# Attention's Q/K parts, V bias, maxima and query stacks moved between engines in a macaron block

### Which function is being tuned?

```python
x = x + 0.5 * ffn(layernorm(x))      # 16 experts, top 2, one shared expert
x = x + attn(layernorm(x))
x = x + 0.5 * ffn(layernorm(x))

def attn(x):
    Q, K, V = (split_heads(x @ w.T + b) for w, b in ((q_w, q_b), (k_w, k_b), (v_w, v_b)))
    S = einsum('hid,hjd->hij', K, Q) * HEAD_DIM ** -0.5
    S = where(i < j, -inf, S - (i - j))      # causal, with a linear decay
    return merge_heads(softmax(S) @ V) @ o_w.T + o_b
```

### Which lines change?

- Q/K parts: the product stays in PSUM. ScalarE rounds it (with the bias) to the first part, TensorE subtracts that part in PSUM by a matmul with minus the identity, ScalarE rounds the rest to the second part, and so once more for the third. The products take four banks in turn instead of two.
- V: its bias, as three bf16 rows made by VectorE in the first FFN, goes into the product by a matmul with ones; ScalarE evicts two tiles at a time.
- The second half's parts and V products, and the last two Q/K products, stand between the score matmuls of the first four heads.
- The maxima are negated by GpSimd (three operations instead of two), and evicted after their transpose by ScalarE.
- GpSimd issues the query stacks' transfers, SyncE the key stacks'; group 2's stacks are loaded ahead of the later parts' stores. SyncE loads o_w, and GpSimd splits it and adds o's bias later, between its other work.

```diff
--- before.py
+++ after.py
...
-        v_bank = [4, 6, 5, 7] * 2
+        qk_bank = [2, 3, 4, 7]
+        v_bank = 6
...
+        def three_more(eng, to, xs, ws, ks, first=False):
+            terms = [(k, a, b) for k in ks for a, b in ((0, 0), (0, 1), (1, 0))]
+            for i, (k, a, b) in enumerate(terms):
+                mm = eng.matmul(to, xs(k, a), ws(k, b), start=first and i == 0, stop=i == len(terms) - 1,
+                                skip_group_check=True)
+            return mm
+        def stack_rows(op, g):
+            c, hg, row = g // 4, g % 4, 0
+            for a, n in ((0, 3), (1, 2), (2, 1)):
+                src = parts_d[op, hg // 2, c].rearrange("i (d h) t -> d i h t", d=HD)
+                src = src[:, :, hg % 2 * G:(hg % 2 + 1) * G, :].rearrange("d i h t -> d i (h t)")
+                src = src[:, a:a + 1, :].to_broadcast([HD, n, G * SEQ]) if op else src[:, 0:n, :]
+                yield (stk_q, stk_k)[op][g % 3][row:row + n * HD, :, :].rearrange("p h t -> p (h t)"), src
+                row += n * HD
...
                 def load_stacks(g):
-                    c, hg = g // 4, g % 4
-                    for it in (4 * c + hg // 2 * 2, 4 * c + hg // 2 * 2 + 1):
+                    for it in parts_of(g):
                         sp.wait_ge(s_pd[it], 16)
                     if g == 0:
                         sp.wait_ge(s_cmb, NT)
                     if g >= 3:
                         sp.wait_ge(s_st, 3 * G * (g - 2))
-                    for op, stk in ((1, stk_k), (0, stk_q)):
-                        row = 0
-                        for a, n in ((0, 3), (1, 2), (2, 1)):
-                            src = parts_d[op, hg // 2, c].rearrange("i (d h) t -> d i h t", d=HD)
-                            src = src[:, :, hg % 2 * G:(hg % 2 + 1) * G, :].rearrange("d i h t -> d i (h t)")
-                            src = src[:, a:a + 1, :].to_broadcast([HD, n, G * SEQ]) if op else src[:, 0:n, :]
-                            dst = stk[g % 3][row:row + n * HD, :, :].rearrange("p h t -> p (h t)")
-                            sp.dma_start(dst, src).then_inc(s_stk[g % 3], 16)
-                            row += n * HD
+                    for dst, src in stack_rows(1, g):
+                        sp.dma_start(dst, src).then_inc(s_stk[g % 3], 16)
...
-                for it in (2, 3, 4):
+                for it in (2, 3):
                     store_parts(it)
                 load_stacks(1)
                 sp.wait_ge(s_row, 2)
                 for i in range(3):
                     decay_rows(i)
-                for it in (5, 6, 7):
+                load_stacks(2)
+                for it in (4, 5, 6, 7):
                     store_parts(it)
                 store_maxima(0)
-                load_stacks(2)
                 store_maxima(1)
+                for it in range(3, 8):
+                    sp.wait_ge(s_pd[it], 16)
+                sp.dma_start(wo_raw[:], o_w).then_inc(s_wos, 16)
...
-            for it in range(8):
-                pool.wait_ge(s_pm, it + 1)
-                pool.tensor_tensor(part[it % 5][:, 2, :], pq[it % 2][:], part[it % 5][:, 1, :], ALU.subtract)\
-                    .then_inc(s_pl, 1)
-            for t in range(NT):
-                pool.tensor_tensor(res[:, t, :], res[:, t, :], ob[:], ALU.add).then_inc(s_resb, 1)
-            for it in range(3, 8):
-                pool.wait_ge(s_pd[it], 16)
-            raw = wo_raw[:]
-            pool.dma_start(raw, o_w).then_inc(s_wos, 16)
-            pool.wait_ge(s_wos, 16)
-            link(pool.tensor_copy(wo[0][:], raw))
-            pool.tensor_tensor(wo[1][:], raw, wo[0][:].bitcast(F32), ALU.subtract).then_inc(s_wo, 1)
+            def load_queries(g):
+                for it in parts_of(g):
+                    pool.wait_ge(s_pd[it], 16)
+                if g == 0:
+                    pool.wait_ge(s_cmb, NT)
+                if g >= 3:
+                    pool.wait_ge(s_st, 3 * G * (g - 2))
+                for dst, src in stack_rows(0, g):
+                    pool.dma_start(dst, src).then_inc(s_stq[g % 3], 16)
+            def negated(g):
+                if g >= 2:
+                    pool.wait_ge(s_mt, g - 1)
+                pool.wait_ge(s_max, QT * G * (g + 1))
+                pool.tensor_scalar(nmax[g % 2][:], mmax[g % 2][:], -1.0, None, ALU.mult)
+                link(pool.tensor_scalar(negm[g % 2][:, 0, :], mmax[g % 2][:], -1.0, None, ALU.mult))
+                pool.tensor_tensor(negm[g % 2][:, 1, :], nmax[g % 2][:], negm[g % 2][:, 0, :], ALU.subtract)\
+                    .then_inc(s_nm, 1)
+            def add_bias(tiles):
+                for t in tiles:
+                    pool.tensor_tensor(res[:, t, :], res[:, t, :], ob[:], ALU.add).then_inc(s_resb, 1)
+            for g in range(3):
+                load_queries(g)
+            negated(0)
+            negated(1)
+            for g in range(3, NG):
+                load_queries(g)
+                if g == 3:
+                    pool.wait_ge(s_wos, 16)
+                    link(pool.tensor_copy(wo[0][:], wo_raw[:]))
+                    pool.tensor_tensor(wo[1][:], wo_raw[:], wo[0][:].bitcast(F32), ALU.subtract).then_inc(s_wo, 1)
+                negated(g - 1)
+                if g in (4, 5):
+                    add_bias(range((g - 4) * NT // 2, (g - 3) * NT // 2))
+            negated(NG - 1)
...
+                act.activation(part[it % 5][:, 0, :], bank[qk_bank[it % 4]][:], ACT.Identity,
+                               bias=qkb[:, op, m:m + 1]).then_inc(s_ph, 1)
+            def part_middle(it):
+                m, op = it // 2 % 2, it % 2
+                act.wait_ge(s_lh, it + 1)
+                act.activation(part[it % 5][:, 1, :], bank[qk_bank[it % 4]][:], ACT.Identity,
+                               bias=qkb[:, op, m:m + 1]).then_inc(s_pm, 1)
+            def part_low(it):
+                m, op = it // 2 % 2, it % 2
+                act.wait_ge(s_lm, it + 1)
+                act.activation(part[it % 5][:, 2, :], bank[qk_bank[it % 4]][:], ACT.Identity,
+                               bias=qkb[:, op, m:m + 1]).then_inc(s_pl, 1)
+            def v_rows(r):
+                act.wait_ge(s_vp, r + 1)
+                to = V[:, 2 * r:2 * r + 2, 0:H * VW].rearrange("p t (h w) -> p t h w", w=VW)[:, :, :, 0:HD]
+                act.activation(to, bank[v_bank][:].rearrange("p (t h w) -> p t h w", t=2, w=HD), ACT.Copy)\
+                    .then_inc(s_v, 1)
+            def maxima_out(g):
+                act.wait_ge(s_mt, g + 1)
+                if g >= 2:
+                    act.wait_ge(s_mr[g % 2], 16 * (g // 2))
+                act.activation(mT[g % 2][:], bank[7][:].bitcast(BF16)[0:2 * G * QT, 0:P], ACT.Copy)\
+                    .then_inc(s_mts, 1)
             load_table(ACT.Sqrt)
             act.wait_ge(s_qkb, 1)
-            for r in range(3):
+            for r in range(2):
                 deviation(1, r)
-                if r < 2:
-                    turn_high(1, r)
-            def part_middle(it):
-                act.wait_ge(s_pr, it + 1)
-                act.activation(part[it % 5][:, 1, :], pq[it % 2][:], ACT.Copy).then_inc(s_pm, 1)
+                turn_high(1, r)
             part_high(0)
+            deviation(1, 2)
             part_high(1)
             part_middle(0)
+            part_middle(1)
+            part_low(0)
+            part_low(1)
             deviation(1, 3)
-            turn_high(1, 2)
             part_high(2)
-            part_middle(1)
             part_high(3)
             part_middle(2)
+            part_middle(3)
+            turn_high(1, 2)
+            part_low(2)
+            part_low(3)
+            act.wait_ge(s_vone, 1)
+            v_rows(0)
             turn_high(1, 3)
-            part_middle(3)
             part_high(4)
-            for it in range(5, 8):
-                part_high(it)
-                part_middle(it - 1)
+            v_rows(1)
+            part_high(5)
+            part_middle(4)
+            part_middle(5)
+            v_rows(2)
+            part_low(4)
+            part_low(5)
+            part_high(6)
+            part_high(7)
+            part_middle(6)
             part_middle(7)
+            v_rows(3)
+            part_low(6)
+            part_low(7)
             load_table(ACT.Exp)
+            maxima_out(0)
...
+                    if i == 0 and n % G == 2 and n < NH - G:
+                        maxima_out(n // G + 1)
...
-            def v_products(tiles):
-                for t in tiles:
-                    if t >= QT:
-                        pe.wait_ge(s_v, t - QT + 1)
-                    three(pe, bank[v_bank[t]][:, 0:D], rows(t), lambda k, b: wa[2][b][:, k, :], None)\
-                        .then_inc(s_vp, 1)
-            def qk_product(it):
+            def v_product(t):
+                r, to = t // 2, bank[v_bank][:]
+                if t % 2 == 0:
+                    if r:
+                        pe.wait_ge(s_v, r)
```

(179 more changed lines are left out.)

### What did one profiled run look like?

One profiled execution on the slowest core, in us unless ns is written; L12 is line 12 of the kernel. 1 busy time (PEld: TensorE's weight loads), 2 busy tenths in 40 slices (PEclk: granted clock), 3 DMA queues, 4 the chain that ended last, 5 costly groups with the idle time before them and its releaser, 6 DMA issues.

```text
span 354.7 us, 6503 instructions
## 1 busy us (share of the span) xinstructions
PE 265.3 (75%) x1891; PEld 196.2 (55%) x1891; DVE 255.5 (72%) x841; ACT 160.8 (45%) x411; POOL 137.2 (39%) x210
## 2 busy tenths in 40 slices
PE   1728628999953998689999999988449169999900
PEld 1528416999940586134444444557239149999800
DVE  8787594888865885987888888357585217888716
ACT  3566533566550263334666566673503015556400
POOL 6008770788871052740000000000027713888730
PEclk9956758999985699656999999999858758999965
DMA  7996927545207028662233330000003252545137
GB/s 236 412 363 195 314 89 233 185 150 171 85 3 230 8 91 263 165 154 55 57 73 91 91 90 3 3 0 3 0 15 107 89 177 78 168 149 166 32 98 257
DMA packets 30321, 45.65 MB, mean 129 GB/s; under 512 B 5902, under 2 KB 23484, under 8 KB 29903
## 3 DMA queue, kind: packets, MB, share of 16 engines
q1 hardware_dynamic: 25694, 36.25, 33.5%
q0 software_dynamic: 4592, 8.98, 7.4%
HBM read 27.99 MB, written 20.61 MB: 137 GB/s over the span
## 4 chain that ended last, share of the span: by engine, by line
PE 34%; DVE 22%; POOL 13%; issue 10%; DMA 10%; SPq 5%; ACT 5%; POOLq 0%; DVEq 0%; ACTq 0%
PE bank L304 18%; POOL results L531 6%; POOL slots_x L517 5%; DMA stk_q<-parts_d 5%; SPq L418 4%; DVE bank L1285 3%; PE bank L891 3%; DVE wl L1052 3%; DMA yg<-results 2%; PE bank L904 2%; PE bank L836 2%; PE bank L928 2%; DVE res L1207 2%; PE bank L738 2%; DVE xn L1067 2%
## 5 line engine op out<-in xcount | busy, mean ns | idle before, releaser
L531 POOL DMA_INDIRECT results<-ysb,yi x62 | 61.4, 991 | 26.3 <-DVE ysb L1188 12.8
L1285 DVE CUSTOM_DVE_ANT_0 bank<-bank,dec 128x512 f32<-128x512 f32 (+3 forms) x128 | 59.9, 513 | 13.1 <-PE bank L891 12.7
L711 ACT ACTIVATE ct<-bank 128x512 f32<-128x512 f32 (+1 forms) x96 | 46.0, 527 | 38.9 <-PE bank L908 38.3
L517 POOL DMA_INDIRECT slots_x<-xn,slot x32 | 34.9, 1092 | 34.9 <-DVE slot L1127 25.9
L891 PE MATMUL bank<-stk_q,stk_k 96*128 96x512 bf16 (+3 forms) x128 | 38.6, 343 | 8.2 <-DVE mmax L1285 4.1
L304 PE MATMUL bank<-wh,xT_h 128*128 x124 | 41.2, 332 | 1.4 <-DVE xT_l L1176 1.4
L628 ACT ACTIVATE xT_h<-bank 128x256 fp32r<-128x256 f32 x62 | 23.8, 385 | 36.9 <-PE bank L836 36.3
L509 POOL COPY xn<-to_row 128x4 int32<-128x4 int32 x8 | 3.3, 409 | 95.2 <-DVE xn L1067 95.1
L1149 DVE TENSOR_TENSOR hm<-sg,bank 128x128 f32<-128x128 f32 x78 | 22.4, 288 | 24.2 <-ACT sg L590 24.1
L590 ACT ACTIVATE sg<-bank 128x128 f32<-128x128 f32 x78 | 21.6, 277 | 39.5 <-PE bank L304 39.5
L1176 DVE TENSOR_TENSOR xT_l<-bank,xT_h 128x256 fp32r<-128x256 f32 x62 | 26.2, 425 | 17.1 <-ACT xT_h L628 17.1
(11 more groups left out here) (176 smaller groups left out, 691.0 us busy)
## 6 DMA issues: line engine op xcount, KB each, us to landing
xb<-slots_x SPq DMA_DIRECT2D x62, 128.5 KB
w_raw<-in_experts SPq DMA_DIRECT2D x17, 384.0 KB, 7.7
yg<-results SPq DMA_DIRECT2D x16, 256.0 KB, 4.7
slots_x<-zeros SPq DMA_DIRECT2D x2, 1285.0 KB, 12.0
parts_d<-part SPq DMA_DIRECT2D x6, 384.0 KB, 3.2
stk_k<-parts_d SPq DMA_DIRECT2D x8, 192.0 KB, 3.4
stk_q<-parts_d SPq DMA_DIRECT2D x8, 192.0 KB, 3.6
slots_x<-zeros SPq DMA_DIRECT2D x1, 1413.5 KB, 7.8
```

The source lines that it names most:

```text
L517: pool.indirect_dma_start(slots_x, where, xn[:, t, :], None)\
L531: pool.indirect_dma_start(results, where, ysb[c % RING][:], None, bounds_check=4 * N - 1, oob_is_err=False).then_inc(s_ys[c % RING], 16)
L711: act.activation(ct[n % 6][:, a:b], bank[2 + i][:, 0:b - a], ACT.Exp).then_inc(s_exp, 1)
L1285: dve.tensor_tensor_reduce(s_i, s_i, dec[:, SEQ - w:SEQ], 1.0, NEG, ALU.add, ALU.max, mmax[g % 2][:, n % G * QT + i:n % G * QT + i + 1])\
```

### How long did it take before?

| | |
|---|---|
| time, median of 3 | 355.39 us (353.17 to 355.82) |
| the profiled execution, its own time | 356.79 us |
| its span in the profile | 354.7 us |
| TensorE busy | 265.3 us (75%) |
| VectorE busy | 255.5 us (72%) |
| ScalarE busy | 160.8 us (45%) |
| GpSimd busy | 137.2 us (39%) |
| 128 score matmuls, L891 | 38.6 us |
| 128 maxima, L1285 | 59.9 us |
| 96 exponentials, L711 | 46.0 us |

### What was expected?

A serial chain to 153.7 us, half-clock TensorE to about 165 us, then TensorE and VectorE waiting on each other: 355.4 - 2.5 - 0.9 - 2.0 - 0.5 = 349.5 us, called 350.0 us, range 345.5 to 356.0.

### Did it help?

Slower: a run takes 0.94% more time than it did.

The changed kernel takes 358.11 us (median of 20 runs, 353.82 to 360.65) against 354.42 us before (20 runs, 350.68 to 356.63): a ratio of 1.0094, 95% interval [1.0059, 1.0129]. It is 0.9% slower.

A forecast was written before the change was run, and what follows sets the result against it.

The forecast's parts named there:

- Its base, 355.4 us: Time of the whole kernel before the change, from which the forecast gains were subtracted.
- The step that failed: Steady-state groups: three query issues of 0.59 us leave SyncE's chain, landing 3.31 us; 0.4 us a group, 2.0 us over five.
- The parts' chain: Up to the first transposed scores: first pair of parts ready about 1.4 us earlier, ScalarE becoming the limit there.
- first transposed scores at 151.2 us: End of the serial chain from Q/K parts through stack loads and first maxima: 2.5 us earlier than 153.7 us.
- ScalarE's queue end at 147 us: Parts stage: ScalarE, with about 6 us more work and four V evictions, ends near 147 us and limits there.
- the gain foreseen (2.5 and 0.9 us): Start of attention: 2.5 us from earlier first transposed scores, 0.9 us off group 2's start.
- half a microsecond for a longer stretch at full clock: TensorE, busier before 150 us, stays at full clock a little longer: 0.5 us gained.
- The other side: GpSimd's transfers land late, its negation holds TensorE 0.8 us in seven groups: 358 us; slower by over 1%: 0.11.

### Why was the prediction wrong?

The prediction said 350.0 us (345.5 to 356.0), faster; the kernel takes 358.11 us, 0.9% slower. Its base, 355.4 us, was a median of three; over 20 runs it is 354.42. The main cause of the loss is the query loads on a second queue, which the prediction had booked as a gain. The profiles show 1.7 us of the 3.7 us in the groups that wait for these loads; the rest they do not place (the profiled execution of the changed kernel was 1.6 us faster than its median).

- **Loads on two queues.** The step that failed: it took three issues of 0.59 us out of the chain of six and kept the landing at 3.31 us, for 0.4 us a group. The issues did go, but what they had covered was time in which the data moved: in both kernels the first data packet starts 1.4 us after the first issue and the data take 4 to 5 us from there. Before, the DMA engines paused between the transfers (busy shares of 1.13, 0.46 and 1.04 in three successive microseconds); in the changed kernel they are full (0.87, 0.98, 0.97), and the load is no shorter. With keys and queries in flight together on SyncE's and GpSimd's queues the last landing takes 5.0 to 5.4 us, and a load takes 6.8 to 7.0 us from first issue to first use (173.79 to 180.75 us) against 6.4 before (175.24 to 181.69). The four groups from the start of group 3 to the start of group 7 take 41.72 us instead of 40.05, a loss of 0.4 us a group where a gain of 0.4 us was forecast. Moved alone into the kernel before, the second queue makes it 1.05% slower (359.19 us, ratio 1.0105 [1.0056, 1.0155]), with TensorE's instruction fetches outside the ends of the loads, as before. Taken back out of the changed kernel it brings 358.11 to 356.09 us (1.0050 [1.0015, 1.0086]), and with 108 instructions that do nothing in both kernels, which move the fetches, 358.43 us (1.0122 [1.0068, 1.0176]) to 353.92 us (1.0000 [0.9964, 1.0036]); a part of that last gap can be a fetch that fell into one load of the slower one. A second queue other than GpSimd's was not tried, so whether any second queue does this is not shown. The Trainium skill says in DMA: Bandwidth & Descriptors, section "Issuing engines are not separate DMA queues", that DMAs issued by sync and GpSimd run on the same 16 engines and that a second issuer saves only issue time. The traces agree, and show more: packets that took 2.7 to 3.3 us of the 16 engines on one queue took 3.4 to 3.8 us on two.

- **A cause the prediction didn't have: instruction fetches.** The change gives TensorE 20 more matmuls with their loads and one more wait. Its 16 KB fetches (17 packets, 0.28 MB on the page of the profile) so start 1.3 to 1.4 us ahead of the last landings of groups 4 and 7, where they had started 1.1 to 1.6 us behind them. With all loads on one queue they start 2.3 to 2.7 us ahead; the last landing then goes from 3.3 to between 4.1 and 4.5 us, TensorE idles 1.3 to 1.8 us, and behind group 4's landing it is at 1.2 GHz for 3.4 us. 41 instructions that do nothing bring the same late landings into the kernel before; its time alone does not decide (355.83 us, 1.0034 [0.9992, 1.0077]). With queries back on SyncE, moving the fetches by 108 such instructions takes the kernel from 356.09 us (1.0050 [1.0015, 1.0086]) to 353.92 us (1.0000 [0.9964, 1.0036]), two intervals that overlap; with only the parts' change, from 357.54 us (1.0078 [1.0041, 1.0115]) to 354.13 us (0.9998 [0.9959, 1.0038]), which is clear. In the changed kernel as it is the fetches add nothing that shows: groups 4 and 7, whose loads end under a fetch, start 10.47 and 10.57 us after the group ahead of them, groups 3 and 5, whose loads meet none, 10.52 and 10.27 us. So the split queue is the main cause, and the fetch lies hidden under it. The 108 instructions gain nothing there either (358.43 us), but they moved a fetch into the load of group 5, so that run is no test without fetches. The Trainium skill, Runtime: NRT & Kernel Launch, section "Instruction fetch mechanics", says that instructions are refilled in blocks of 16 KiB by a DMA queue of their own and that this is mostly hidden. The size and the separate queue agree with the traces; from the loads beside it the fetch isn't hidden, as the landings of 4.1 to 4.5 us show.

- **The parts' chain.** The prediction had the first parts ready 1.4 us earlier, and so they were: the first stack load starts at 130.59 us instead of 131.95 (131.35 in the second profile). It had the first transposed scores at 151.2 us, 2.5 us earlier. They came at 155.86 us, 2.2 us later. It had ScalarE's queue end at 147 us; it ended at 151.61, because TensorE's order makes the parts wait for V products and scores, and the scores of head 4 wait 1.38 us for the last part. The size was wrong, and so was what it is worth: group 3 starts 59.6 us behind the gather of the first FFN, as in a second profile of the kernel before (an execution of 354.89 us). Group 2's stacks are there without the wait of 0.87 us and TensorE keeps full clock to 155 us; that these two make up for the late start is likely, but no run tried them apart. Neither the gain foreseen (2.5 and 0.9 us) nor a loss shows.

- **The clock.** The prediction gave half a microsecond for a longer stretch at full clock. Right in kind: the granted clock over 145 to 151 us went from 0.53 to 1.00, and the half clock is over by 160 us. It was counted from the first profile of the kernel before, which had half clock until 166 us; a second profile had full clock back at times from 156 us on, so what of this is the change's is open.

- **The other side.** The strongest way to a slower kernel that it named had GpSimd's transfers landing late, which is near to what happened (SyncE's landed late with them), and GpSimd's negation holding TensorE by 0.8 us a group, which didn't: the three steps take 0.25, 0.24 and 0.22 us, done within 0.8 us of their start and, in groups 2 to 6, 0.2 to 0.7 us ahead of the transpose that needs them; only for group 1 and the last did TensorE stand idle for them, 0.49 and 0.93 us. With and without the negation on GpSimd the kernel takes 353.92 and 354.13 us (fetches moved, queries on SyncE). It had given that case 358 us, and a slower kernel a chance of 0.11; that the figure matches is luck, since the negation was most of it. VectorE's relief of 0.7 us in ten was worth nothing, because the load, not VectorE, closes the group.

### What carries over to other kernels?

Where a stage waits for a load that is a burst of transfers, look at how busy the DMA engines are in the burst before taking issues off its chain: a second queue shortens only the issues, and can make the last landing later, as GpSimd's beside SyncE's did here. Changes that leave such a loop alone can still slow it by moving instruction fetches into its last transfers; so before blaming the changed stage, compare the start and length of each period behind it, and move the fetches with idle instructions as a control.

### What did the runs show of the hardware?

- A 16 KB instruction packet takes 0.9 to 1.8 us (8.0% of 16 engines over 1 us is 1.3 us). On one queue, 2.3 to 2.7 us ahead of the last landing of a load, it delays that landing by about 1 us; in the first half of the load it delays an issue by 0.7 to 1.0 us.
- Reached waits on TensorE aren't free where they stand in the way: 60 instructions ahead of its first matmul moved that from 6.8 to 10.6 us and the routing behind it by 4.3 us, about 60 to 70 ns each, an estimate from the two traces. Where TensorE idled 5.3 us for VectorE, 41 of them moved nothing (22.15 us against 22.10).
- Time lost in attention partly came back behind it: with groups 3 to 7 slower by 3.4 us through 41 idle instructions the rest took 116.5 us instead of 118.5, at a granted clock of 0.74 instead of 0.65 over 255 to 290 us. One profile each; why the clock is granted so stays open, and so is how the engines share packets between two queues.
